# Decay masks of a state-space layer: head differences by TensorE, or by a broadcast of minus L with a maximum and biased exponentials

### Which function is being tuned?

```
proj = hidden @ in_proj_w.T                    # 2048 x 4096 by 4096 x 10304
gate, hbc, dt = split(proj)
xBC  = silu(causal_conv4(hbc) + bias)          # x: 64 heads x 64, B, C: 8 groups x 128
dt_p = softplus(dt + dt_bias);  A = -exp(A_log)
state = state * exp(dt_p * A) + (dt_p * x) * B # a scan over 2048 tokens, per head
y    = state . C + x * D
yn   = y * rsqrt(mean(y*y over a group) + eps) * norm_weight * silu(gate)
x    = layernorm(hidden + yn @ out_proj_w)
x    = layernorm(x + x @ W_up.T + lora(top-1 expert of x))
```

### Which lines change?

The differences are no longer made by TensorE. Minus L is written once, before the first unit, to DRAM (`lt_sp`, head and token as a row), and a DMA broadcasts the 8 x 128 values of a unit to all 128 partitions (`lt`). VectorE takes the maximum with minus L of the row's own token (`nls_rep`), and ScalarE computes exp(-max + (-L_k)) in eight activations with a bias per partition: since max(-L_l, -L_k) - (-L_k) is minus the clipped difference, the exponential is the same, in f32. The buffer `lt` is single. Beside it the convolution's taps and silus become steps of their own with four accumulators, and Y, Z, S and R move to earlier nominal times.

```diff
-    tab_sp = dint("tab_sp", 4 * 128, 8 * GW, F32)
+    tab_sp = dint("tab_sp", 5 * 128, 8 * GW, F32)
+    lt_sp = dint("lt_sp", NCH * 64, 128, F32)
+    def nls_rep(g, c):
+        return f32ap(O_LS[g % 2] + c * 32, [[1, 8], [0, 128]])
-    cacc = [f32v(O_CACC + 1024 * i, 256) for i in range(2)]
+    lt = f32v(O_LT, 1024)
+    cacc = [f32v(O_CACC + 1024 * i, 256) for i in range(4)]
# steps: nominal times
-        steps += [(t, 1, ("A", u)), (t + 1, 1, ("B", u)), (t + 2, 1, ("C", u)), (t + 4, 1, ("X", u)),
-                  (t + 5, 1, ("Y", u)), (t + 6, 1, ("Z", u)), (t + 7, 1, ("S", u)), (t + 8, 1, ("R", u)),
+        steps += [(t - 1.2, 1, ("M", u)), (t, 1, ("A", u)), (t + 1, 1, ("B", u)), (t + 2, 1, ("C", u)), (t + 4, 1, ("X", u)),
+                  (t + 4.6, 1, ("Y", u)), (t + 5.5, 1, ("Z", u)), (t + 5.9, 1, ("S", u)), (t + 7.6, 1, ("R", u)),
-            steps += [(t + 3 + 1.0 * k, 1, ("conv", (kb + 1) * 6 + u % 2 * 3 + k)) for k in range(3)]
+            for k, (t_tap, t_conv, t_silu) in enumerate(((1.7, 2.5, 5), (2.6, 3.6, 6.2), (3.8, 6, 7.2))):
+                n = (kb + 1) * 6 + u % 2 * 3 + k
+                steps += [(t + t_tap, 1, ("tap", n)), (t + t_conv, 1, ("conv", n)), (t + t_silu, 1, ("silu", n))]
+        steps.append((t_unit[u - 1] + 2.2 if u else t_tab + 26, 1, ("lt", u)))
# SyncE
+            elif kind == "lt":
...
+                if u > 0:
+                    e.wait_ge(AA.sem, AA.at(u - 1, "e1"))
+                e.dma_start(lt, bass.AP(lt_sp, c * 8192 + g * 1024, [[0, 128], [1, 1024]])).then_inc(
+                    d_lt, 16)
# TensorE, step A
-                for jb in range(2):
-                    if u > 0:
-                        e.wait_ge(VA.sem, VA.at(u - 1, f"min{jb}"))
-                    for j4 in range(4):
-                        h = g * 8 + jb * 4 + j4
-                        o = (PSC, PSD)[jb][0:128, j4 * 128:(j4 + 1) * 128]
-                        e.matmul(o, head_col(O_ID2, h), hl(c), start=True, stop=False)
-                        mm = e.matmul(o, hl(c), head_col(O_NID2, h), start=False, stop=True)
-                    mm.then_inc(PA.sem, 1)
# ScalarE, step B
-                    e.wait_ge(VA.sem, VA.at(u, f"min{jb}"))
+                    e.wait_ge(v_max, u + 1)
                     if u > 0:
                         e.wait_ge(VA.sem, VA.at(u - 1, f"scm{jb}"))
-                    e.activation(m_w[jb], dm_w[jb], AF.Exp).then_inc(AA.sem, 1)
+                    for j in range(4 * jb, 4 * jb + 4):
+                        i = e.activation(m_w[jb][:, j % 4 * 128:(j % 4 + 1) * 128], lt[:, j * 128:(j + 1) * 128],
+                                         AF.Exp, scale=-1.0, bias=nls_col(g, c, j))
+                    i.then_inc(AA.sem, 1)
# VectorE: step A goes, step M comes
-                for jb in range(2):
-                    e.wait_ge(PA.sem, PA.at(u, f"m{jb}"))
-                    if u > 0:
-                        e.wait_ge(AA.sem, AA.at(u - 1, f"e{jb}"))
-                    e.tensor_scalar(dm_w[jb], (PSC, PSD)[jb][:, 0:512], 0.0, None, ALU.min).then_inc(VA.sem, 1)
+                e.wait_ge(d_lt, 16 * (u + 1))
+                e.tensor_tensor(lt, lt, nls_rep(g, c), ALU.max).then_inc(v_max, 1)
```

More of the change, by code:

```diff
@@ L16 @@
 O_PH = 147456
-O_HL = O_PH
+O_LT = O_PH
+O_CACC = O_PH + 39552
 O_TAB = O_PH + 4096
@@ L27 @@
 O_YXD = O_PH + 35456
-O_DM = O_PH + 39552
 O_MW = O_PH + 43648
@@ L31 @@
 O_SCG = O_PH + 49792
-O_CACC = O_PH + 50304
 O_EVAC = O_PH + 52352
 O_STM = O_PH + 56448
+O_LS = (O_PH + 58880 + 528, O_PH + 64704)
 O_C = O_PH + 58880
@@ L144, in build_mamba @@
     epsc = f32v(O_C + 2400, 1)
-    O_ID2, O_NID2 = O_C + 2432, O_C + 2560
     cw_s = f32v(O_C + 2688, 192)
@@ L148, in build_mamba @@
     nw_s = f32v(O_C + 3648, 32)
-    O_NEGA, O_DTB, O_DREP = O_STM, O_STM + 256, O_C + 3776
-    O_XDT = O_C + 4032
+    O_NEGA, O_DTB, O_DREP = O_STM, O_STM + 256, O_C + 2432
+    O_XDT = O_C + 3776
     crow = [f32v(O_XBC + 28672 + 256 * i, n, 0, 1) for i, n in enumerate((64, 64, 64, 4))]
@@ L168, in build_mamba @@
     O_A2 = O_T[7] + 4096
-    t_a2 = f32v(O_A2, 512)
+    t_a2 = f32v(O_A2, 256)
+    lt_st = [f32v((O_LT, O_HBC)[k // 2] + k % 2 * 2048, 512, 0, 64) for k in range(4)]
     zero = bfv(O_HBC, 192)
@@ L174, in heads_rep, with nls_col @@
         return f32ap(byte, [[8, 8], [0, NCH], [1, 8]])
[L177 to L181, removed]
+    def nls_col(g, c, j):
+        return f32v(O_LS[g % 2] + (c * 8 + j) * 4, 1)
+    def nls_rep(g, c):
+        return f32ap(O_LS[g % 2] + c * 32, [[1, 8], [0, 128]])
     def tab_rep(q, c, g):
@@ L206, in build_mamba @@
     yxd = [f32v(O_YXD + 2048 * i, 512) for i in range(2)]
-    dm_w = [f32v(O_DM + 2048 * i, 512) for i in range(2)]
+    lt = f32v(O_LT, 1024)
     m_w = [bfv(O_MW + 1024 * i, 512) for i in range(2)]
@@ L265, in build_mamba @@
     d_tab = [sem(f"d_tab{i}") for i in range(2)]
+    d_ls = [sem(f"d_ls{i}") for i in range(2)]
     d_hb = [sem(f"d_hb{i}") for i in range(2)]
@@ L288, in build_mamba @@
     AB = Steps(sem("a_tab"), "abs exp ln eL eS ed")
-    p_tab, p_lfm, v_hl, v_a2 = sem("p_tab"), sem("p_lfm"), sem("v_hl"), sem("v_a2")
+    p_tab, p_lfm, v_ltm, v_a2 = sem("p_tab"), sem("p_lfm"), sem("v_ltm"), sem("v_a2")
+    d_ltm, v_max = sem("d_ltm"), sem("v_max")
+    d_lt = sem("d_lt")
     a_tap, v_conv, a_conv = sem("a_tap"), sem("v_conv"), sem("a_conv")
-    PA = Steps(sem("p_a"), "tr m0 m1")
-    VA = Steps(sem("v_a"), "min0 min1 scg scm0 scm1")
+    p_tr = sem("p_tr")
+    VA = Steps(sem("v_a"), "scg scm0 scm1")
     AA = Steps(sem("a_a"), "xtm e0 e1")
@@ L366, in build_mamba @@
     steps += [(t_tab + 24, 1, ("tab", 0)), (t_first + 1, 1, ("hb", 0)), (t_first + 1.1, 1, ("hb", 1))]
+    steps += [(t_first + 5.2 + k, 1, ("tap", k)) for k in range(6)]
     steps += [(t_first + 6 + k, 1, ("conv", k)) for k in range(6)]
+    steps += [(t_first + 7.5 + k, 1, ("silu", k)) for k in range(6)]
     for u, t in enumerate(t_unit):
         g, c = u // NCH, u % NCH
-        steps += [(t, 1, ("A", u)), (t + 1, 1, ("B", u)), (t + 2, 1, ("C", u)), (t + 4, 1, ("X", u)),
-                  (t + 5, 1, ("Y", u)), (t + 6, 1, ("Z", u)), (t + 7, 1, ("S", u)), (t + 8, 1, ("R", u)),
+        steps += [(t - 1.2, 1, ("M", u)), (t, 1, ("A", u)), (t + 1, 1, ("B", u)), (t + 2, 1, ("C", u)), (t + 4, 1, ("X", u)),
+                  (t + 4.6, 1, ("Y", u)), (t + 5.5, 1, ("Z", u)), (t + 5.9, 1, ("S", u)), (t + 7.6, 1, ("R", u)),
                   (t + 9, 1, ("yn", u))]
@@ L522, in sync_prog @@
                 e.wait_ge(AB.sem, AB.at(0, "ed"))
-                for q, t in enumerate((t_dtp, t_eL, t_eS, t_s1)):
+                for q, t in enumerate((t_dtp, t_eL, t_eS, t_s1, t_x)):
                     e.dma_start(rows(tab_sp, 8 * GW, q * 128, 128, 0, 8 * GW), t).then_inc(d_tst, 16)
+            elif kind == "F":
+                k, = n
+                e.wait_ge(v_ltm, k + 1)
+                if k == 2:
+                    e.wait_ge(d_zero, 16)
+                e.dma_start(bass.AP(lt_sp, k * 4 * 8192, [[128, 64], [8192, 4], [1, 128]]),
+                            lt_st[k]).then_inc(d_ltm, 16)
+            elif kind == "lt":
+                u, = n
+                g, c = u // NCH, u % NCH
+                if u == 0:
+                    e.wait_ge(d_ltm, 16 * (NCH // 4))
+                if u > 0:
+                    e.wait_ge(AA.sem, AA.at(u - 1, "e1"))
+                e.dma_start(lt, bass.AP(lt_sp, c * 8192 + g * 1024, [[0, 128], [1, 1024]])).then_inc(
+                    d_lt, 16)
             elif kind == "tab":
@@ L527, in sync_prog @@
                 if g == 0:
-                    e.wait_ge(d_tst, 64)
+                    e.wait_ge(d_tst, 80)
                 elif g >= 2:
@@ L534, in sync_prog @@
                                 d_tab[g % 2], 16)
+                if g == 0:
+                    e.wait_ge(v_cst, 7)
+                elif g >= 2:
+                    e.wait_ge(AA.sem, AA.at((g - 1) * NCH - 1, "e1"))
+                e.dma_start(f32v(O_LS[g % 2], GW), rows(tab_sp, 8 * GW, 4 * 128, 128, g * GW, GW)).then_inc(
+                    d_ls[g % 2], 16)
             elif kind == "hb":
@@ L646, in pe_prog @@
             e.wait_ge(d_row[i], 16)
-            e.wait_ge(v_cst, 7 + i)
+            e.wait_ge(v_cst, 3 + i)
             n = csrc[i][1]
             e.matmul(PSG[0:128, 0:n], onesrow, crow[i], start=True, stop=True).then_inc(p_cst, 1)
-        e.wait_ge(v_cst, 11)
+        e.wait_ge(v_cst, 7)
         e.wait_ge(d_wdt, 16)
@@ L689, in pe_prog @@
                 for q in range(4):
-                    mm = e.matmul(PSF[0:128, q * 128:(q + 1) * 128], t_a2[:, q * 128:(q + 1) * 128], triu,
+                    mm = e.matmul(PSF[0:64, q * 128:(q + 1) * 128], t_a2[:, q * 64:(q + 1) * 64], triu,
                                   start=True, stop=True)
@@ L697, in pe_prog @@
                 if u == 0:
-                    e.wait_ge(v_hl, NCH // 4)
+                    e.wait_ge(v_ltm, NCH // 4)
                     e.wait_ge(VB.sem, VB.at(0, "S"))
```

(51 more changed lines are left out.)

### What did one profiled run look like?

One profiled execution on the slowest core, in us unless ns is written; L12 is line 12 of the kernel. 1 busy time (PEld: TensorE's weight loads), 2 busy tenths in 40 slices (PEclk: granted clock), 3 DMA queues, 4 the chain that ended last, 5 costly groups with the idle time before them and its releaser, 6 DMA issues.

```text
span 4558.1 us, 72679 instructions; the slowest of 8 cores (4535.9 to 4558.1 us)
## 1 busy us (share of the span) xinstructions
PE 4382.9 (96%) x23412; PEld 2060.9 (45%) x23412; DVE 2325.8 (51%) x3493; ACT 1465.0 (32%) x2589; POOL 1632.6 (36%) x1503
## 2 busy tenths in 40 slices
PE   6799999999999999999999789999999999999996
PEld 3345544444544444454444334444444444444442
DVE  0156666666676767667676244433332333233344
ACT  0035455555545455555544221112121111110000
POOL 1014343434444343434434311114442344334455
PEclk9899999999999999999999889999999999999998
DMA  9456665665656666666633878868885787668885
GB/s 160 74 101 104 107 106 100 113 107 97 110 99 110 103 102 108 103 105 108 108 68 68 182 168 201 203 174 229 236 238 177 213 227 224 181 208 279 278 261 194
DMA packets 381870, 698.90 MB, mean 153 GB/s; under 512 B 107416, under 2 KB 226328, under 8 KB 349336
## 3 DMA queue, kind: packets, MB, share of 16 engines
q1 hardware_dynamic: 296680, 399.30, 33.5%
q0 software_dynamic: 20304, 177.49, 26.9%
q10 hardware_dynamic: 64512, 117.47, 7.4%
HBM read 668.12 MB, written 245.42 MB: 200 GB/s over the span
## 4 chain that ended last, share of the span: by engine, by line
PE 48%; DVE 17%; ACT 15%; issue 8%; POOL 3%; DMA 3%; SPq 2%; another core or an unknown queue 1%; DVEq 1%; ACTq 1%; POOLq 0%
PE PS L755 36%; DVE AR L1008 10%; PE PS L665 9%; ACT L845 3%; ACT L870 3%; POOL AR L1246 3%; ACT AR L805 2%; SPq L501 2%; ACT AR L868 2%; DVE AR L1051 2%; DVE AR L1048 2%; DVE AR L1039 1%; ACT AR L854 1%; DMA AR<-xt 1%
## 5 line engine op out<-in xcount | busy, mean ns | idle before, releaser
L665 PE MATMUL PS<-AR 128*128 128x512 bf16 x10240 | 2260.3, 380 | 62.0 <-DMA AR<-xt 35.7
L755 PE MATMUL PS<-AR 128*128 128x512 bf16 x8192 | 1817.7, 382 | 46.0 <-DVE AR L1074 29.1
L665 PEld LDWEIGHTS PS<-AR 128*128 128x128 bf16 x10240 | 996.9, 98 | 1229.3 <-issue 74.4
L755 PEld LDWEIGHTS PS<-AR 128*128 128x128 bf16 x8192 | 792.4, 98 | 1035.3 <-issue 112.0
L1008 DVE SCALAR_TENSOR_TENSOR AR<-AR 128x256 f32<-128x256 bf16 x1152 | 715.0, 628 | 180.1 <-ACT AR L805 96.4
L1269 POOL TENSOR_TENSOR AR<-AR 128x512 f32<-128x512 f32 x248 | 361.8, 1459 | 1135.0 <-ACT AR L905 1135.0
L1105 DVE TENSOR_TENSOR AR<-PS,AR 128x512 f32<-128x512 f32 x256 | 177.1, 692 | 1048.6 <-PE PS L755 1048.6
L905 ACT ACTIVATE AR<-AR 128x512 f32<-128x512 f32 x256 | 161.5, 631 | 1234.5 <-DVE AR L1105 1218.6
L1246 POOL TENSOR_TENSOR AR<-AR 128x512 f32<-128x512 f32 x128 | 162.2, 1268 | 835.2 <-DVE AR L1051 835.2
L946 DVE CAST AR<-PS 128x512 bf16<-128x512 f32 x320 | 218.1, 682 | 271.3 <-PE PS L665 204.9
L845 ACT ACT_TABLE_LOAD x127 | 162.9, 1283 | 480.7 <-DVE AR L1008 480.7
(11 more groups left out here) (119 smaller groups left out, 2865.6 us busy)
## 6 DMA issues: line engine op xcount, KB each, us to landing
AR<-win_t POOLq DMA_DIRECT2D x80, 1024.0 KB, 9.1
AR<-wu_bf SPq DMA_DIRECT2D x75, 1024.0 KB, 7.4
AR<-wo_bf SPq DMA_DIRECT2D x64, 1024.0 KB, 7.6
wo_bf<-wout_t POOLq DMA_DIRECT2D x32, 1024.0 KB, 17.6
wu_bf<-wup_t POOLq DMA_DIRECT2D x32, 1024.0 KB, 18.4
AR<-xt SPq DMA_DIRECT2D x128, 256.0 KB, 7.1
r_sp<-AR ACTq DMA_DIRECT2D x128, 256.0 KB, 7.3
AR<-r_sp SPq DMA_DIRECT2D x128, 256.0 KB, 7.8
```

Source lines behind the costliest of these rows:

```text
L665: mm = e.matmul(ps[0:128, 0:TT], wtile(i)[:, dc * 128:(dc + 1) * 128], xsl(it, dc), start=(dc == 0), stop=(dc == 31))
L755: mm = e.matmul(ps[0:128, 0:TT], w2(tile_of[G], dc), ysl(tt, dc), start=(dc == 0 and mat == 0), stop=(dc == 31))
```

### What were the times without the change?

| what | value |
|---|---|
| time, median of 3 runs | 4550.67 us (4546.5 to 4569.93) |
| the profiled execution's own time / span of its slowest core | 4559.63 us / 4558.1 us |
| spans of the 8 cores | 4535.9 to 4558.1 us |
| busy share of the span: PE, PE weight load | 96%, 45% |
| busy share: DVE, ACT, POOL | 51%, 32%, 36% |
| L665, matmuls of the input projection | 10240, 2260.3 us |
| L755, matmuls of the later projections | 8192, 1817.7 us |
| HBM traffic | 200 GB/s over the span |

### What was expected?

TensorE was taken to bound the stage: 4550.67 us less 114 us of removed matmuls gives 4437, plus 4 us for new waits, 4441 us; 8 in 10 between 4425 and 4480 us, faster by over 0.5% at 0.91.

### Faster or slower?

The edit cost 1.6% of the run time.

| kernel | median us | ratio to the kernel before |
|---|---|---|
| before | 4550.67 | |
| changed | 4625.7 (4623.48 and 4627.84) | 1.0156 (1.0125 to 1.0187) |

The account below looks back on a forecast made before the run.

Parts of the forecast that it names:

- the sixteen matmuls took 0.89 us a unit: TensorE, each of 128 units: sixteen 128x128 matmuls removed, 0.89 us a unit, 114 us in all.
- Whatever TensorE no longer executes comes off the end, as long as nobody makes it wait: Stage from 400 to 2450 us: TensorE, busy 2041.14 of 2050 us, is the bound, so removed matmuls shorten the run.
- 4 us into the sum for new waits: Allowance for small new waits, added to 4437 us to give 4441 us.
- Spare time on other engines; both stay under 80%: VectorE (70% busy) and ScalarE (51%) absorb the replacement work: 0.6 us more a unit; exponentials 2.4 to 3.0 us for 1.25.
- The load is issued some 10 us ahead of the maximum: Broadcast of 512 KB a unit: issued early enough, since a 1024 KB weight load lands in 9.1 us.
- The path named for a slower kernel: Late single-buffer broadcast blocks VectorE's maximum and PSUM casts: 2 us a unit, 256 us, near 4690; slower by over 0.5%: 0.05.
- Taps, silus and Y move inside slack, priced at nothing: Reordered steps in each unit: they move within slack that TensorE's rows do not show as a wait, cost zero.

### Why was the prediction wrong?

**That the sixteen matmuls took 0.89 us a unit and that TensorE would no longer spend it: right.** Worked out from the traces TensorE needs 17.24 us a unit before and 16.35 after. A good part of this can be had: with the broadcast double-buffered and the norm step moved behind the next unit's exponentials, units came every 16.73 us and the kernel took 4505.4 us, although its first unit began 24 us later (the room for the second buffer was taken from the casts' output buffers).

**"Whatever TensorE no longer executes comes off the end, as long as nobody makes it wait": the condition failed, and this is the step that broke.** I read a busy share of 2041 in 2050 us as the only bound, and put 4 us into the sum for new waits. TensorE then waited 79.4 us for the masks and 45.2 us for the last silu, where it had waited 8.5 us before. The trace of before showed a second bound right below the first: a loop of ScalarE and VectorE, each in program order, that closed in 17.07 us, which is also the median distance of two units there. It took over at once. The main cause of the measured outcome has two parts:

1. The loop through exponentials, products, convolutions, the last silu, the norm step and the copy turns in 17.3 us (the median of the changed kernel), and eats the whole gain. With all broadcast loads after the first left out, the kernel took 4550.3 us against 4550.67 before, with units every 17.29 us. With the loads double-buffered, the norm step (with the store of its result) moved behind the next unit's exponentials brought 4586.2 down to 4505.4 us, with TensorE's work unchanged. It made the loop shorter by 0.64 us and did not open it: the convolution's taps then wait for the norm, and units still take 16.73 us, above TensorE's 16.35.
2. The single broadcast buffer lands late in every ninth unit or so, and that is the loss beyond the kernel before: 4625.7 us with the loads, 4550.3 without.

**"Spare time on other engines; both stay under 80%": the shares were right and the conclusion wrong.** VectorE was at 70% and ScalarE at 56% in the stage, each idle mostly because it waited for the other, and VectorE for the late load too. The unit was also taken as 16.2 us long; it was 17.35 us before, and TensorE alone would need 16.35. The single costs were near: the maximum took 1.25 us (at most 1.97 forecast), the eight exponentials 2.44 us (2.4 to 3.0). The Trainium skill, "ScalarE: Activation LUTs", section "What ACT_TABLE_LOAD costs", gives 280 ns and 0.833 ns a column for an activation with a bias per partition, and an overlap of 93 ns between neighbours. The estimate from these is 387 ns for 128 columns and 2.44 us for eight, and the trace agrees with 390 ns and 2.44 us. Of that length only about 0.4 us lay in the loop: with two 512-column exponentials instead the kernel fell from 4586.2 to 4537.7 us, 49 us in 127 units.

**"The load is issued some 10 us ahead of the maximum": right in the median, 6.9 us to landing, and wrong in the worst case.** Issued 0.8 us behind 2 MB of weight traffic it needed 20.7 us, and the twelve loads issued so took 14.8 us or more. The path named for a slower kernel was this one, but at 2 us in each unit and 4690 us; it was 75 us in all, concentrated in 18 units, and its chance was set too low because I took the median time of one load as the time of every load. It also took another way: through ScalarE's exponentials to TensorE's product with the masks. For a cast out of PSUM, the way that was named, TensorE did not wait once between the units.

**"Taps, silus and Y move inside slack, priced at nothing": the order was worth something.** With the old order of these steps put back (loads double-buffered in both) the kernel took 4618.3 against 4586.2 us. The new order removes the wait for GpSimd's sum from the loop but puts the silu of the unit's third convolution there instead.

What stays open: whether the late norm step, with all four output buffers of the casts kept and a second broadcast buffer elsewhere, reaches 4481 us (4505.4 less the 24 us of the late start) was not tried. Nor was the norm step tried behind the taps, where VectorE would not wait for it. With the norm step late and a single broadcast buffer the kernel took 4643.8 us, and its stalls were only counted, not taken apart.

### What carries over to other kernels?

Before crediting work taken off the busiest engine, follow one turn of the other engines in the timeline, from an instruction to the same one of the next unit: if it closes without a gap in about the time of the busiest engine, it is the next bound, whatever the busy shares are. To get below it, move a step that nobody in this unit waits for (here the norm) behind the start of the next unit's chain, and look at what then stands behind it: here it was the taps, for which VectorE waited 1.95 us. Give a periodic load the time of its worst neighbour, not its median, and two buffers.

### What did the runs show of the hardware?

A wait cost TensorE more than its length. Windows of the changed kernel around a unit whose broadcast came late (stretch and its length in us; busy us and count of PE, its weight loads, DVE, ACT and POOL; granted clock, DMA share, GB/s):

```profile
1466.00:1470.50 4.50, 0.00 (x0) 0.02 (x1) 2.96 (x6) 3.32 (x10) 0.00 (x0) 0.50 0.31 93
1470.50:1476.00 5.50, 5.27 (x19) 2.15 (x21) 4.98 (x11) 2.60 (x5) 0.35 (x1) 0.50 0.34 122
1476.00:1480.00 4.00, 4.00 (x20) 1.87 (x19) 3.45 (x5) 1.30 (x4) 1.66 (x2) 0.99 0.00 0
```

TensorE was idle for 7.79 us, from 1462.7 to 1470.5 us. The granted clock was 1.00 before (1440 to 1462 us) and 0.50 from about 1466 to 1476 us: of its two levels, 2.4 and 1.2 GHz, the lower one, over the second half of the idle time and over the first 5.5 us in which TensorE was busy again. Then it was back at the higher. The next 32 matmuls took 9.43 us and not 7.07 as the 32 before the wait. So the stall cost 10.2 us. In the kernel whose broadcast was loaded only once TensorE waited 2.8 us at most inside the units, and the clock of the stage was 1.00.

VectorE was slower while GpSimd worked. The product of 512 bf16 columns that started at 1211.72 us took 1.25 us, beside two operations of GpSimd (1210.64 to 1212.68 us); this one ran while GpSimd was idle (1462.6 to 1475.6 us):

```profile
1468.56 0.43 DVE L1059 TENSOR_TENSOR AR<-AR 128x512 bf16<-128x512 bf16 x1 [0.73 <-ACT AR L885]
```

Over the whole run with the double-buffered load the same product took 0.42 us at the least and 1.25 in the median. What the two engines share is not shown here.

A table load held ScalarE for 1.28 us, with at most 0.1 us between it and its neighbours. The Trainium skill, "ScalarE: Activation LUTs", section "What ACT_TABLE_LOAD costs", gives 1283 ns and a further drain of 1380 ns; the trace agrees with the first and shows no such drain: the loads at 1207.11 and 1224.68 us are followed by their activations at 1208.40 and 1225.98 us, and the instruction ahead of the second ends at 1224.60 us. The measurement decides.
